# A two-block transformer kernel on one core: the beginning of the first attention is put in another order

## The chip, the cores and the metric

The kernel runs on one core of one Trainium2 chip. The metric is the device time of one execution of the whole program, in microseconds, lower is better; the number given for a kernel is the median of its runs. The engines of the core are TensorE (PE in the profile, with PEld for its weight loads), VectorE (DVE), ScalarE (ACT), GpSimd (POOL) and SyncE (SP), which issues most of the DMA transfers.

## The reference

The program is six sublayers in a row on x of 8 x 512 x 256 numbers in float32. The change lies in the second one alone, the first attention:

```python
x = x + 0.5 * _L0_ffn_ref(_layernorm(x), ...)      # experts that choose their tokens
x = x + _L0_attn_ref(_layernorm(x), ...)           # this attention
x = x + 0.5 * _L0_ffn_ref(_layernorm(x), ...)
x = x + 0.5 * _L1_ffn_ref(_layernorm(x), ...)      # 16 experts, 4 for each token
x = x + _L1_attn_ref(_layernorm(x), ...)
x = x + 0.5 * _L1_ffn_ref(_layernorm(x), ...)

def _L0_attn_ref(x, wq, wk, wv, in_proj_w, in_proj_b, out_w, out_b):   # b=8, m=512, d=256, 16 heads of 16
    q = _rope(x @ wq.T); k = _rope(x @ wk.T); v = _rope(x @ wv.T)
    qh = (q @ wqi.T + bqi).reshape(b, m, h, hd)     # and kh, vh likewise
    scores = jnp.einsum('bqhd,bkhd->bhqk', qh, kh) / jnp.sqrt(jnp.float32(hd))
    scores = jnp.where(causal, scores, -jnp.inf)
    attn = jax.nn.softmax(scores, axis=-1)
    o = jnp.einsum('bhqk,bkhd->bqhd', attn, vh).reshape(b, m, d)
    return o @ out_w.T + out_b
```

## The kernel before, in words

Each sublayer is a block of its own: all engines meet at a barrier, then run their own written list of instructions, and meet again at the end. They are kept in step by semaphores that the code names. The first attention is the function `attention0`; its buffers carry the tag b_ in the profile. It walks over 8 batches of 512 rows. A batch is 32 steps of scores (4 groups of heads, 8 steps each), and beside each step PE does a job for the batch after it: the normalised rows turned (x), the first products (q1, k1, v1), the rotation, the second products (q2, k2, v2), and the spreading of q and k over the array's rows (sq, sk). Since each batch prepares the next, the first batch's jobs stand ahead of the loop in a list of their own, BEFORE, and behind it 11 steps of scores (LEAD) that the loop is to be ahead by. This part, from the stage's barrier at 564 us to the first exponential at 657.7 us, is what the change rearranges.

Every matrix product is made of three (high times high, low times high, high times low parts, lines 60 to 62), so each operand is split: ACT copies the high part (x_hi, w_hi, r_hi), and DVE or GpSimd subtracts it (x_lo, w_lo, r_lo). The path of one of q, k, v ahead of the loop is: PE makes q1 in two halves, DVE multiplies each with cos and sin into `turn` (L2071, L2072), GpSimd adds the halves into r_f (`rotate`, L1963 and L1964), ACT copies r_hi, GpSimd subtracts r_lo (`low`, L1969), PE makes q2, ACT takes q_hi and DVE q_lo (L1904, L2076). The q1, q2, sq and other products share three PSUM banks (b_m_ps), taken in the order of the list, so a product waits until the one three places earlier has been taken out.

The statistics of a batch's rows are on DVE: `tile_stats` (L1994) on the loaded rows b_xs, `moments` (L1999 to L2005), `first_root` (L2008, L2009), three times `better_root` (L2012 to L2015, 4 numbers to a partition), and `normalise` (L2022), whose end lets PE turn the rows. In the run-up of scores PE makes one step into b_s_ps (L1770, L1775), and DVE takes its maxima (L2047) before PE may make the next.

The loads are issued by SP in a row on one queue: the rows, seven weights, the mask and placement constants (into the buffer `turn`), cos, sin, two biases, the rows again for the residual. All weights count on one semaphore, all constants on another, and PE begins only when the constants are converted and the first low parts of the weights exist:

```python
pe.wait_ge(wl_done, 1)
pe.wait_ge(c_done, 3)
for job in BEFORE[:-1]:
```

## Time and profile before

| | |
|---|---|
| median of 3 runs | 4223.28 us (4214.3 to 4228.52) |
| the profiled execution's own time | 4221.2 us |
| its span, first to last instruction | 4219.3 us |
| PE busy over the span | 3408.0 us, 81% |
| DVE, ACT, POOL busy | 57%, 48%, 29% |
| the first attention's run-up | 564 to 656 us |
| its batches | 656 to 1330 us |

The page's shares are means over six different stages. For a change that touches 92 us of 4219 they say little; what counts is which engine waits for which in these 92 us, and that is read from the timeline and the windows.

### The profile page before, as it was taken

Reading aid. Unit: us, or ns where it says so; the run is one execution under the profiler, and the core shown is the slowest. Engines: PE = TensorE matmul, PEld = TensorE weight load, DVE = VectorE, ACT = ScalarE, POOL = GpSimd, SP = SyncE. Lnnn points to the kernel's source line nnn. Section 1 sums busy time; section 2 is a strip of 40 time slices with the busy share of each in tenths; the row PEclk is TensorE's granted clock in tenths of the full one; section 3 lists DMA queues with packets and bytes.
Section 4 is the critical chain, followed back from the end, with each engine's and each line's share of the span. In section 5 each row is a group of like instructions: output and inputs, shape, how many; then the busy total and the mean of one; then the engine's idle time right before and its main releaser. Section 6 shows DMA issues by size and latency. Waiting matters only on the chain. (4 is left out here: it accounts for less than half of the span.)

```text
span 4219.3 us, 71315 instructions
## 1 busy us (share of the span) xinstructions
PE 3408.0 (81%) x23668; PEld 2582.5 (61%) x23669; DVE 2388.2 (57%) x4826; ACT 2007.5 (48%) x4064; POOL 1204.3 (29%) x1030
## 2 busy tenths in 40 slices
PE   4599948989897379982698699999999999369742
PEld 4499934555554369972597566656656665259732
DVE  4644446656664544437755576676576665775443
ACT  1566624444443266653444365565565555344310
POOL 2154321121211134532464022022112200246554
PEclk6699978999997589995799899999999999579976
DMA  3243220000002143424355301011001100435542
GB/s 124 92 108 89 34 63 6 17 17 26 17 16 96 42 131 81 89 32 140 104 167 151 130 26 31 3 30 31 24 9 31 32 6 1 145 106 169 159 126 86
DMA packets 209034, 293.92 MB, mean 70 GB/s; under 512 B 32992, under 2 KB 170208, under 8 KB 208480
## 3 DMA queue, kind: packets, MB, share of 16 engines
q1 hardware_dynamic: 155744, 176.32, 12.6%
q0 software_dynamic: 52992, 113.82, 11.5%
q8 instruction: 163, 2.67, 0.3%
q14 instruction: 135, 1.11, 0.1%
HBM read 193.20 MB, written 96.86 MB: 69 GB/s over the span
## 5 line engine op out<-in xcount | busy, mean ns | idle before, releaser
L2456 ACT ACTIVATE e_prob<-e_s_ps,e_small 128x512 f32<-128x512 f32 x512 | 346.9, 684 | 174.3 <-PE e_t_ps L2346 90.3
L2592 DVE TENSOR_REDUCE e_small<-e_s_ps 128x2 f32<-128x1024 f32 x256 | 313.1, 1224 | 137.7 <-PE e_s_ps L2333 130.3
L1864 ACT ACTIVATE b_pt<-b_t_ps 128x1024 f32<-128x1024 f32 (+3 forms) x256 | 180.8, 706 | 311.1 <-PE b_t_ps L1796 310.1
L2547 POOL TENSOR_TENSOR e_wide<-e_small,const 128x512 f32<-128x512 f32 x64 | 66.6, 1041 | 774.6 <-DVE e_small L2681 774.6
L2346 PE MATMUL e_t_ps<-const,e_prob 128*128 128x128 f32 x2048 | 270.0, 274 | 9.8 <-ACT e_pt L2445 6.1
L2367 PE MATMUL e_z_ps<-e_pt,e_v 128*64 128x512 f32 x1024 | 275.5, 617 | 0.4 <-DVE e_zf L2688 0.4
L2346 PEld LDWEIGHTS e_t_ps<-const,e_prob 128*128 128x128 f32 x2048 | 235.2, 141 | 56.5 <-issue 21.8
L2047 DVE TENSOR_REDUCE b_small<-b_s_ps 128x2 f32<-128x1024 f32 (+3 forms) x256 | 209.8, 820 | 84.9 <-PE b_s_ps L1775 80.8
L2598 DVE COPY e_pt<-e_t_ps 128x512 f32<-128x512 f32 x256 | 175.5, 685 | 70.4 <-PE e_t_ps L2346 64.6
L692 DVE TENSOR_TENSOR ae_h_lo<-ae_hid,ae_h_hi 128x512 fp32r<-128x512 f32 x128 | 88.7, 693 | 205.9 <-ACT ae_h_hi L639 183.8
L692 DVE TENSOR_TENSOR ce_h_lo<-ce_hid,ce_h_hi 128x512 fp32r<-128x512 f32 x128 | 88.6, 693 | 206.0 <-ACT ce_h_hi L639 182.8
L943 POOL DMA_INDIRECT f_xg<-xn_rows_dram,f_small x144 | 140.2, 974 | 154.7 <-DVE f_small L1366 69.1
L943 POOL DMA_INDIRECT d_xg<-xn_rows_dram,d_small x144 | 139.5, 969 | 155.9 <-DVE d_small L1366 69.2
L2333 PEld LDWEIGHTS e_s_ps<-e_k_hi,e_q_hi 64*128 64x128 f32 x512 | 47.7, 183 | 204.3 <-ACT e_prob L2456 148.0
L1770 PE MATMUL b_s_ps<-b_k_all,b_q_all 64*128 64x256 f32 (+3 forms) x512 | 110.5, 428 | 59.1 <-DVE b_small L2047 52.2
L539 POOL DMA_INDIRECT x_dram<-ae_y,a_idx x64 | 103.6, 1619 | 189.8 <-ACT ae_y L625 175.2
L539 POOL DMA_INDIRECT x_dram<-ce_y,c_idx x64 | 103.3, 1614 | 189.9 <-ACT ce_y L625 175.3
L952 POOL DMA_INDIRECT f_w_hi<-o_rows_dram,f_small x128 | 124.7, 975 | 113.9 <-DVE f_big L1457 53.7
L1963 POOL TENSOR_TENSOR b_r_f<-b_turn 128x512 f32<-128x512 f32 x24 | 30.9, 1287 | 440.1 <-DVE b_turn L2072 438.7
L2445 ACT ACTIVATE e_pt<-e_t_ps 128x512 f32<-128x512 f32 x256 | 153.5, 600 | 2.2 <-PE e_t_ps L2346 2.2
L62 PE MATMUL ce_o_ps<-ce_w_hi,ce_h_lo 128*128 128x256 f32 x512 | 144.9, 283 | 0.0
L62 PE MATMUL ae_o_ps<-ae_w_hi,ae_h_lo 128*128 128x256 f32 x512 | 144.9, 283 | 0.0
(779 smaller groups left out, 11223.6 us busy)
## 6 DMA issues: line engine op xcount, KB each, us to landing
o_rows_dram<-d_big SPq DMA_DIRECT2D x36, 512.0 KB
o_rows_dram<-f_big SPq DMA_DIRECT2D x36, 512.0 KB
ae_raw<-w_dram SPq DMA_DIRECT2D x16, 1024.0 KB
ce_raw<-w_dram SPq DMA_DIRECT2D x16, 1024.0 KB
d_big<-x_dram SPq DMA_DIRECT2D x16, 512.0 KB, 8.9
f_big<-x_dram SPq DMA_DIRECT2D x16, 512.0 KB, 9.2
d_raw<-m_dram SPq DMA_DIRECT2D x54, 128.0 KB, 3.4
f_raw<-m_dram SPq DMA_DIRECT2D x54, 128.0 KB, 3.4
```

The source lines that it names most:

```text
L62: return pe.matmul(out, a_lo, b_hi, start=False, stop=stop, skip_group_check=True)
L539: gp.indirect_dma_start(out=x_out, out_offset=bass.IndirectOffsetOnAxis(ap=idx[:, e, c:c + 1], axis=0), in_=y[:, g, t], in_offset=None, co ...
L692: dve.tensor_tensor(h_lo[:, n % RING], hid[:, n % 2], h_hi[:, n % RING].bitcast(F32), ALU.subtract).then_inc(hid_lo, 1)
L943: gp.indirect_dma_start(out=xg[:, j % BODY], out_offset=None, in_=xn_rows, in_offset=bass.IndirectOffsetOnAxis(ap=token_i[:, j:j + 1], axi ...
L1864: act.activation(pt[:, kt % 2, a, :, 0:width], t_ps[:, :, 0:width], ACT.Exp).then_inc(p_ready, 1)
L2047: dve.tensor_reduce(nm[:, o % 2, qt, 2 * a:2 * a + 2], s_ps[:, :, 0:(qt + 1) * P], AX.X, ALU.max, negate=True).then_inc(mx_ready, 1)
L2346: last = pe.transpose(t_ps[:, h, kt * P:(kt + 1) * P], prob[:, bank_of(s) + h, kt * P:(kt + 1) * P], ident)
L2367: last = pe.matmul(z_ps[rows, 0], v[:, pr // 4, kt, c:c + DK1], pt[:, buf, h, kt], start=(kt == 0), stop=(kt == QT - 1), skip_group_check= ...
L2445: act.activation(out, in_, ACT.Copy, scale=scale).then_inc(done, 1)
L2456: act.activation(prob[:, at], s_ps[:, at], ACT.Exp, bias=nmx[:, at:at + 1], accum_out=sums[:, buf, h * QT + s:h * QT + s + 1]).then_inc(p_ ...
L2592: dve.tensor_reduce(nmx[:, at:at + 2], s_ps[:, at:at + 2], AX.X, ALU.max, negate=True).then_inc(mx_ready, 1)
L2598: dve.tensor_copy(pt[:, buf, 1, :, s * P:(s + 1) * P], t_ps[:, 1].rearrange("p (k q) -> p k q", k=QT)).then_inc(pt_dve, 1)
```

## The change

1. SP issues the mask right behind the first three weights, and the residual's rows behind the second batch's rows. Weights have two semaphores, the mask one, cos and sin one, the biases one.
2. The zeroing of v (128x4096) and its column of ones go from DVE to GpSimd; the zeroing of nm_wide stays on DVE, later.
3. PE turns the first rows as soon as they are normalised; it waits for the low parts of the weights ahead of q1, and for the constants ahead of sq.
4. ACT copies w_hi of the first three weights and x_hi first, then the constants, then the other weights. DVE subtracts the first w_lo, then x_lo; the other w_lo, and the scaling of the bias, stand between q1 and k1.
5. DVE does the statistics of the second batch ahead of q1's rotation, its `better_root` and `normalise` between k1 and q2.
6. r_lo of the first q, k and v is subtracted on DVE and no longer on GpSimd (the new `low`).
7. The first step of scores stands right behind sq and sk of group 2; v2 stands beside steps 1 and 2, sq and sk of group 3 beside steps 4 and 5.

The core of the diff:

```diff
-        BEFORE += [(kind, 2, a) for kind in ("sq", "sk") for a in range(2)] + [("v2", 0), ("v2", 1)]
-        BEFORE += [(kind, 3, a) for kind in ("sq", "sk") for a in range(2)] + [("n", 3)]
+        BEFORE += [(kind, 2, a) for kind in ("sq", "sk") for a in range(2)]
+        BESIDE = {1: [("v2", 0)], 2: [("v2", 1)], 4: [("sq", 3, a) for a in range(2)], 5: [("sk", 3, a) for a in range(2)]}
+        BEFORE_SCORES = len(BEFORE)
+        BEFORE += [job for unit in sorted(BESIDE) for job in BESIDE[unit]] + [("n", 3)]
...
+            for n, w in enumerate((wq, wk, wv)):
+                weight(n, w, w_in[0])
+            sp.dma_start(given, mask).then_inc(given_in, 16)
+            for n, w in enumerate((wqi, wki, wvi, wo)):
+                weight(n + 3, w, w_in[1])
...
-            sp.dma_start(x_res[:], xv[0]).then_inc(xr_in, 16)
             sp.wait_ge(xn_ready, 1)
             sp.dma_start(xs[:], xv[1]).then_inc(xs_in, 16)
+            sp.dma_start(x_res[:], xv[0]).then_inc(xr_in, 16)
...
-            pe.wait_ge(wl_done, 1)
-            pe.wait_ge(c_done, 3)
-            for job in BEFORE[:-1]:
+            for job in BEFORE[:BEFORE_SCORES]:
+                if job == ("q1", 0):
+                    pe.wait_ge(wl_done, 1)
...
+                if job == ("sq", 2, 0):
+                    pe.wait_ge(c_done, 3)
                 do(job, None, 0)
             for unit in range(LEAD):
+                for job in BESIDE.get(unit, ()):
+                    do(job, None, 0)
...
+            gp.memset(v[:], 0.0).then_inc(gp_own, 1)
+            gp.wait_ge(gp_own, 1)
+            gp.memset(v[:, :, :, :, DK0:DK0 + 1], 1.0).then_inc(v_clear, 1)
             for kind in "qkv":
                 rotate(kind, 0, None)
-                low(kind, 0, None)
...
+            def low(n):
+                dve.wait_ge(r_hi_done, n + 1)
+                lo(r_lo[:], r_f[:], r_hi[:], r_lo_done)
...
             normalise(0, GT, None, True)
             dve.wait_ge(wh_done, 1)
             lo(w_lo[:, 0:3], raw[:, 0:3], w_hi[:, 0:3], wl_done)
+            for job in BEFORE[:2]:
+                do(job, None, 0)
+            dve.memset(nm_wide[:].bitcast(F32), 0.0)
+            tile_stats(1)
+            moments()
+            first_root()
+            dve.wait_ge(rope_in, 32)
```

VectorE's list at the stage's start, before:

```order
L2124 MEMSET b_v 128x4096
L2125 MEMSET b_v 128x128
L2126 MEMSET b_nm_wide 128x512
L1994 BN_STATS b_small<-b_xs 128x6 x4
...
L2022 TENSOR_SCALAR b_xn<-b_xs,b_small 128x256 x4
L2134 TENSOR_SCALAR b_small<-b_small 128x2
L1989 TENSOR_TENSOR b_w_lo<-b_pt,b_w_hi 128x1536
L2138 SCALAR_TENSOR_TENSOR b_w_lo<-b_pt,b_w_hi 128x512
L1989 TENSOR_TENSOR b_w_lo<-b_pt,b_w_hi 128x1536
L1989 TENSOR_TENSOR b_x_lo<-b_m_ps,b_x_hi 128x512 x2
L2071 TENSOR_TENSOR b_turn<-b_m_ps,b_cos 128x512
```

The same place in the changed kernel, on to the first rotations:

```order
L2011 BN_STATS b_small<-b_xs 128x6 x4
...
L2039 TENSOR_SCALAR b_xn<-b_xs,b_small 128x256 x4
L2006 TENSOR_TENSOR b_w_lo<-b_pt,b_w_hi 128x1536
L2006 TENSOR_TENSOR b_x_lo<-b_m_ps,b_x_hi 128x512 x2
L2156 MEMSET b_nm_wide 128x512
L2011 BN_STATS b_small<-b_xs 128x6 x4
...
L2088 TENSOR_TENSOR b_turn<-b_m_ps,b_cos 128x512
L2089 TENSOR_TENSOR b_turn<-b_m_ps,b_sin 128x512
L2165 SCALAR_TENSOR_TENSOR b_w_lo<-b_pt,b_w_hi 128x512
L2006 TENSOR_TENSOR b_w_lo<-b_pt,b_w_hi 128x1536
```

The zeroing has left the head of the list, x_lo stands behind one w_lo instead of three, and a second set of statistics stands ahead of the first rotation. GpSimd's list at the stage's start, before:

```order
L1963 TENSOR_TENSOR b_r_f<-b_turn 128x512
L1964 TENSOR_TENSOR b_r_f<-b_turn 128x512
L1969 TENSOR_TENSOR b_r_lo<-b_r_f,b_r_hi 128x1024
L1963 TENSOR_TENSOR b_r_f<-b_turn 128x512
L1964 TENSOR_TENSOR b_r_f<-b_turn 128x512
L1969 TENSOR_TENSOR b_r_lo<-b_r_f,b_r_hi 128x1024
```

And GpSimd's list now:

```order
L1994 MEMSET b_v 128x4096
L1996 MEMSET b_v 128x128
L1978 TENSOR_TENSOR b_r_f<-b_turn 128x512
L1979 TENSOR_TENSOR b_r_f<-b_turn 128x512
L1978 TENSOR_TENSOR b_r_f<-b_turn 128x512
L1979 TENSOR_TENSOR b_r_f<-b_turn 128x512
```

The subtraction is gone from its list ahead of the loop, the zeroing stands at its head. TensorE's list at the first steps of scores, before (two v2 products stand ahead of what is shown):

```order
L1703 MATMUL b_m_ps<-b_k_hi,b_place_c 128x512 x2
L1703 MATMUL b_m_ps<-b_k_lo,b_place_c 128x512 x2
L1770 MATMUL b_s_ps<-b_k_all,b_q_all 128x512 x2
L1775 MATMUL b_s_ps<-b_mask_b,b_ident_b 128x128 x4
L1770 MATMUL b_s_ps<-b_k_all,b_q_all 128x512 x2
L1775 MATMUL b_s_ps<-b_mask_b,b_ident_b 128x128 x4
```

And TensorE's list now, from sk of group 2 on:

```order
L1712 MATMUL b_m_ps<-b_k_hi,b_place_c 128x512 x2
L1712 MATMUL b_m_ps<-b_k_lo,b_place_c 128x512 x2
L1779 MATMUL b_s_ps<-b_k_all,b_q_all 128x512 x2
L1784 MATMUL b_s_ps<-b_mask_b,b_ident_b 128x128 x4
L60 MATMUL b_m_ps<-b_w_hi,b_r_hi 128x256
...
L62 MATMUL b_m_ps<-b_w_hi,b_r_lo 128x256
L1779 MATMUL b_s_ps<-b_k_all,b_q_all 128x512 x2
L1784 MATMUL b_s_ps<-b_mask_b,b_ident_b 128x128 x4
```

Step 0 of the scores now comes ahead of v2, whose 12 products stand between two steps.

## Rows read from the trace of the kernel before

**Rows 1.** Windows: us, busy PE, PEld, DVE, ACT, POOL, PEclk, DMA share, GB/s

```profile
584.70:612.00 27.30, 16.29 (x50) 12.43 (x50) 19.48 (x43) 4.66 (x7) 9.72 (x6) 0.75 0.00 1
633.90:656.00 22.10, 11.15 (x76) 6.11 (x74) 10.38 (x13) 2.22 (x4) 0.00 (x0) 0.54 0.00 1
656.00:1330.00 674.00, 609.71 (x5902) 374.09 (x5900) 401.79 (x741) 325.25 (x517) 121.56 (x71) 0.95 0.06 17
```

**Rows 2.** Timeline of the DMA queue (start, us), and landing times of b_xs

```profile
564.42 0.38 SPq L1657 DMA_DIRECT2D b_xs<-x_dram  x1
...
DMA to landing us min/median/max: 3.7/3.8/6.3
```

**Rows 3.** Timeline of the second attention's start: the same loads, its own stage

```profile
2384.56 0.36 SPq L2273 DMA_DIRECT2D e_xs<-x_dram  x1
...
2388.34 1.40 DVE L2615 BATCH_NORM_STATS2 e_small<-e_xs 128x6 f32<-128x256 f32 x4 [8.18 <-DMA e_xs<-x_dram]
...
2391.11 1.91 ACT L2445 ACTIVATE e_wq_hi<-e_pt 128x2048 fp32r<-128x2048 f32 x1 [17.95 <-DMA e_pt<-aq_dram]
```

**Rows 4.** Timeline of DVE, 565 to 576 us

```profile
565.36 3.47 DVE L2124 MEMSET b_v<- 128x4096 f32 x1 [16.83 <-PEq L437]
...
569.61 1.34 DVE L1994 BATCH_NORM_STATS2 b_small<-b_xs 128x6 f32<-128x256 f32 x4
...
571.53 0.17 DVE L2003 TENSOR_SCALAR b_small<-b_small 128x4 f32<-128x4 f32 x1
...
572.41 0.16 DVE L2012 TENSOR_TENSOR b_small<-b_small 128x4 f32<-128x4 f32 x1
...
574.80 1.38 DVE L2022 TENSOR_SCALAR b_xn<-b_xs,b_small 128x256 f32<-128x256 f32 x4
```

**Rows 5.** Timeline of all engines, 579 to 589 us

```profile
579.85 0.42 ACT L1855 ACTIVATE b_ident_b<-b_turn 128x256 bf16<-128x256 f32 x1 [29.57 <-DMA b_rows_b<-b_row_dram]
...
584.73 1.97 PE L1739 MATMUL b_m_ps<-const,b_xn 128*128 128x128 f32 x8 [37.46 <-DVE b_w_lo L1989]
...
585.42 1.75 DVE L1989 TENSOR_TENSOR b_w_lo<-b_pt,b_w_hi 128x1536 fp32r<-128x1536 f32 x1
...
588.52 0.77 PE L60 MATMUL b_m_ps<-b_x_hi,b_w_hi 128*128 128x512 f32 x1 [1.82 <-DVE b_x_lo L1989]
```

**Rows 6.** Timeline of all engines, 595 to 612 us

```profile
595.46 1.29 POOL L1963 TENSOR_TENSOR b_r_f<-b_turn 128x512 f32<-128x512 f32 x1 [37.79 <-DVE b_turn L2072]
...
599.21 2.35 POOL L1969 TENSOR_TENSOR b_r_lo<-b_r_f,b_r_hi 128x1024 fp32r<-128x1024 f32 x1 [1.23 <-ACT b_r_hi L1855]
...
601.66 0.77 PE L60 MATMUL b_m_ps<-b_r_hi,b_w_hi 128*128 128x512 f32 x1 [4.62 <-issue]
...
601.84 1.18 DVE L1999 TENSOR_TENSOR b_small<-b_small 128x4 f32<-128x4 f32 x1
...
607.77 3.52 DVE L2022 TENSOR_SCALAR b_xn<-b_xs,b_small 128x256 f32<-128x256 f32 x4
...
612.00 0.79 PE L60 MATMUL b_m_ps<-b_x_hi,b_w_hi 128*128 128x512 f32 x1 [4.54 <-DVE b_q_lo L2076]
```

**Rows 7.** Timeline of all engines, 619 to 640 us

```profile
619.39 0.49 PE L1703 MATMUL b_m_ps<-b_q_hi,b_place_c 32*128 32x512 f32 x2 [1.61 <-DVE b_k_lo L2076]
...
621.60 1.08 ACT L1855 ACTIVATE b_k_all<-b_m_ps 128x512 fp32r<-128x512 f32 x2 [0.39 <-PE b_m_ps L1703]
...
626.10 0.58 PE L60 MATMUL b_m_ps<-b_w_hi,b_r_hi 128*128 128x256 f32 x1 [4.50 <-POOL b_r_lo L1969]
...
633.91 0.50 PE L1770 MATMUL b_s_ps<-b_k_all,b_q_all 64*128 64x512 f32 x2
...
639.27 0.96 DVE L2047 TENSOR_REDUCE b_small<-b_s_ps 128x2 f32<-128x768 f32 x1 [1.02 <-PE b_s_ps L1775]
```

**Rows 8.** A group of GpSimd by form, and one DVE row of the timeline

```profile
L215 POOL TENSOR_SCALAR ar_xn<-ar_xs,ar_small 128x256 f32<-128x256 f32 x16 | 20.0, 1262 | 20.5 <-DVE ar_small L342 20.5
...
690.66 2.35 DVE L2057 CAST b_nm_wide<-b_small 128x32 fp32r<-128x32 f32 x1
```

More of the change, by code:

```diff
@@ L1929, in batch @@
                                     high(kind, b + 1, b)
-            act.wait_ge(c_in, 80)
+            act.wait_ge(w_in[0], 48)
+            copy(w_hi[:, 0:3], raw[:, 0:3], wh_done)
+            for job in BEFORE[:2]:
+                do(job, None, 0)
+            act.wait_ge(given_in, 16)
             copy(ident_b[:], given[:, 8:10], c_done)
@@ L1934, in _ @@
             copy(place_c[:], given[:, 0:8], c_done)
-            act.wait_ge(w_in, 16 * NW)
-            copy(w_hi[:, 0:3], raw[:, 0:3], wh_done)
+            act.wait_ge(w_in[1], 64)
             copy(w_hi[:, 3], raw[:, 3], wh_done, scale=SCALE)
             copy(w_hi[:, 4:NW], raw[:, 4:NW], wh_done)
-            for job in BEFORE[:-1]:
+            for job in BEFORE[2:]:
                 if job == ("q2", 0):
@@ L1947, in _ @@
                 do(job, None, 0)
-            do(("n", 3), None, 0)
             over_batches(act, batch)
@@ L2122, in batch @@
                             next_norm(s, b)
-            st.link(dve.memset(v[:], 0.0))
-            dve.memset(v[:, :, :, :, DK0:DK0 + 1], 1.0)
-            dve.memset(nm_wide[:].bitcast(F32), 0.0)
+            def low(n):
+                dve.wait_ge(r_hi_done, n + 1)
+                lo(r_lo[:], r_f[:], r_hi[:], r_lo_done)
             tile_stats(0)
@@ L2150, in _ @@
                     normalise(0, GT, None)
+                    dve.wait_ge(bias_ready, 1)
+                if job == ("v1", 1):
+                    low(1)
+                do(job, None, 0)
             for unit in range(LEAD):
+                for job in BESIDE.get(unit, ()):
+                    if job == ("v2", 0):
+                        low(2)
+                        dve.wait_ge(v_clear, 1)
+                    do(job, None, 0)
                 maximum(unit, unit // STEPS, unit // STEPS, unit % STEPS)
```

39 lines of the change are left out of this document (20 added, 19 removed).

## The prediction, as it was made before the changed kernel ran

> **What bounds the kernel now.** I took the windows first. Between the stage's barrier and its loop nothing is full: from 584.7 to 612 PE is busy 16.3 of 27.3 us, from 633.9 to 656 it is busy 11.2 of 22.1 and DVE 10.4 [rows 1]. So this part is a chain across engines, and a step taken out of the chain shortens the whole program, as long as the loop behind it does not wait for something else. The loop (656 to 1330 us) has PE busy 609.7 of 674 us [rows 1]. It needs no input from outside but rows that are loaded a batch ahead, so it should begin earlier by whatever the run-up saves and take as long as before.
>
> Then the timeline, for the chain's links. The reader is to see four waits in it. First: the rows are normalised at 574.80 + 1.38 = 576.18 [rows 4], but PE turns them only at 584.73, because ACT waited for all constants until 579.85 and PE for w_lo behind them [rows 5]. Second: PE waits for r_lo, which GpSimd subtracts in 2.35 us, until 601.66. Third: it waits for q_lo until 612.00, which stands on DVE behind the second batch's statistics and a normalisation that took 3.52 us instead of 1.38 [rows 6, 4]. Fourth: between the end of sk (621.60 + 0.6 for its first copy) and the first step of scores (633.91) lie v's r_lo, v2 and sq, sk of group 3 [rows 7].
>
> **The change, link by link.** All sums are in the profiled execution's own times (4221.2 us; the median of the three runs is 2.1 us above it).
>
> *Start.* The zeroing (3.47 us and two short ones, 565.36 to 569.61) leaves DVE [rows 4]. The statistics then start when the rows land. This trace doesn't show when that is, since they had landed by 569.61. The second attention's start shows it: issue at 2384.56, statistics at 2388.34, so 3.78 us, with weights queued behind as here [rows 3]. With the issue at 564.42 [rows 2] that is 568.20, 1.4 us earlier than 569.61. Statistics to the end of `normalise` took 576.18 - 569.61 = 6.57 us, so the rows are ready at 574.8. The first three weights are three quarters of a megabyte; in the second attention a whole megabyte behind the rows had landed 6.6 us after the rows' issue [rows 3], here 571.0. ACT's w_hi is done long before 574.8 and DVE's w_lo follows `normalise` while PE turns the rows. PE starts at 574.85 instead of 584.73: 9.9 us. From there to q1 I keep 588.52 - 584.73 = 3.8 us [rows 5]: q1 at 578.65.
>
> *To the rotation of q.* Before, 595.46 - 588.52 = 6.9 us [rows 5, 6]. Now DVE has the second batch's statistics ahead of q1. Its rows are issued at 574.8 and land 3.8 to 6.3 us later [rows 2]; the 6.3 can only be the load behind the full queue here, and one of the transfers ahead of it, the residual's rows, now comes behind. Still I take the late end, 581.1, since the rest of the queue is as long. Statistics and first root take 572.41 - 569.61 = 2.8 us [rows 4], so q1's two rotation pairs (1.3 us each) begin at 583.9 instead of the 581.6 at which the first half is there, and GpSimd starts at 586.6: 8.0 us after q1, a loss of 1.0 (with the early end, none).
>
> *To q2.* Before 601.66 - 595.46 = 6.2 us: two additions of 1.3, r_hi, and 2.35 for r_lo [rows 6]. Now r_lo is on DVE: 1024 elements at 1.75/1536 us [rows 5] are 1.2 us. But the other w_lo (1.75 and 0.6, both inputs in SBUF) now meet GpSimd's additions. The row at 601.84 shows what happens then: a 4-element subtraction on DVE took 1.18 us where its kind takes 0.16, with GpSimd at its addition [rows 6, 4]. The two engines take turns. DVE comes first here, so between 0 and 2.4 us go onto GpSimd's 2.5; I take all 2.4. Behind it DVE does k1's first pair (1.3) and r_lo (1.2): 2.5 + 2.4 + 2.6 = 7.5 us. q2 at 594.1, 7.6 earlier than 601.66.
>
> *To v1's second half.* Before 612.00 - 601.66 = 10.3. Now DVE does r_lo, k1's second pair (1.3), the three better roots (2.4, and up to 2.5 held up by the rotation of k), `normalise` (1.4, with no subtraction on GpSimd beside it: the 3.52 of [rows 6] goes), q_lo (0.75): 602.2, 9.8 earlier. *To sq*: before 619.39 - 612.00 = 7.4 [rows 6, 7]; r_lo of k now stands on DVE behind v1's pair, some 0.6 later than GpSimd had it. sq at 610.2: 9.2 earlier.
>
> *To the third step's maxima.* Before 639.27 - 619.39 = 19.9 us [rows 7]. Now, counted from sq: first copy of k_all 2.8, step 0 and its maxima 2.2 (together 5.0), r_lo of v 1.3, v2's first half 2.55 (of the 7.8 us from 626.10 to 633.91 some 2.7 are sq and sk, so 5.1 are both halves), step 1 0.95, second half 2.55, step 2 1.0: 13.4. That is 6.5 less. sq and sk of group 3 (1.0 us each) fit beside maxima of 0.96 and 0.69 with 0.4 over.
>
> Mask, semaphores and the later residual load cost nothing: the constants are needed at sq, 30 us later, and the residual at the end of the first batch. If that cover were gone, the three copies of the constants on ACT would cost their time, 0.42 us for the first [rows 5] and an estimated 1.6 for all by their widths.
>
> **Sum:** 9.2 + 6.5 - 0.4 = 15.3 us, 4221.2 to 4205.9, that is 0.36%; against the median of 4223.3, 4208.
>
> **The zeroing on GpSimd** has no row. Bounds: DVE does it in 3.47 us [rows 4]; at the pace of GpSimd's subtraction (2.35 us for 1024 [rows 6]) 9.4 us; at that of its slowest form (1262 ns for 256 [rows 8]) 20.2 us. It matters through DVE: the row at 690.66 shows a 32-element copy on DVE taking 2.35 us, exactly GpSimd's subtraction, and `normalise` in [rows 6] likewise. If the zeroing holds DVE up in that way, the first to meet it is L2003, 1.9 us into the statistics, at 570.1. Up to 4.5 us it is then free. Zeroing reads nothing and computes nothing, so I take it near DVE's 3.5.
>
> The Trainium skill ("SBUF — State Buffer", Who interferes with whom) says that DVE instructions in a two-port mode (`copy`, `cast`, `tensor_scalar`) are held up by any GpSimd instruction, those with two SBUF inputs only by one that reads SBUF. By that rule L2003 would be held up and the small additions not; the held-up cast and subtraction above agree with it. "GPSIMD Engine Reference" (Engine selection) calls GpSimd roughly line-rate for one input; 4096 elements would by it be an estimated 3.4 us at that page's clock of 1.2 GHz, and the sum above would stand.
>
> **Rivals.**
> - *The zeroing blocks the statistics.* Nothing but the missing row speaks for or against it. At 9.4 us it ends at 575.0 instead of 570.1: 4.9 us later, a gain of 10.4 and 4213. At 20.2 us the 15.7 us of delay eat the whole gain: 4223. Chance 0.13.
> - *The run-up gives back.* v2 stands in a loop in which PE and DVE already wait for each other, in turn. If r_lo of v, v2, its addition into v (0.7) and the maxima all come one behind the other in steps 1 and 2, 1.3 us more go in each, and the held-up roots and roughly 1.5 us of late rows come on top: gain 11, 4212. Chance 0.12.
> - *Less is lost than I count.* The w_lo slip between the additions (2.4), the rows land early (1.0), and PE gets its full clock in the run-up, which was 0.54 from 633.9 to 656 [rows 1]; a full-clock step would save 0.4 us. Gain 18 to 22, 4200 to 4203. Chance 0.15.
> - *Slower: the loop gets a lower clock.* It was granted 0.95 over 674 us with PE busy 609.7 [rows 1]. Only if another rhythm at the loop's start lowered it to 0.907 would it lose the 28 us at which the program is slower by 0.3% (609.7 x (0.95/0.907 - 1) = 29). The loop's list is the same, which speaks against it. Time from 4236. Chance 0.02.
>
> The forecast itself (gain 12.7 to 18) has 0.58.
>
> **Numbers.** 0.3% is 12.7 us, about what a measurement of this kernel can tell from no change; the forecast lies just beyond it. Faster by more: nine tenths of the forecast (0.52), the third rival (0.15), little of the first two (0.03): 0.70. Slower 0.02. Within: 0.28. The range takes the second and third rival and most of the first, and 2 to 5 us for a median of few runs (4214 to 4228 before): 4198 to 4218.
>
> **What would show it.** PE's first turn of rows at 575, q1 at 579, first step of scores near 613, first exponential near 642 instead of 657.7. GpSimd's zeroing over before 570. GpSimd's first addition starting or ending late beside w_lo. The loop as long as before (674 us). I am wrong if the statistics' small instructions stretch to microseconds, if DVE waits for the second rows past 581, or if the steps of scores beside v2 take longer than 4 us each.

## The result, and the profile after

| kernel | median | lowest to highest | runs |
|---|---|---|---|
| before, same chip | 4219.37 us | 4210.24 to 4228.52 | 10 |
| after | 4204.73 us | 4198.28 to 4213.81 | 10 |
| before, second comparison | 4231.29 us | 4225.63 to 4240.19 | 15 |
| after, second comparison | 4217.03 us | 4212.46 to 4225.74 | 10 |

The ratio of after to before is 0.9967, with a 95% interval of 0.9958 to 0.9977, in the first comparison and 0.9967 (0.9957 to 0.9976) in the second: 14.6 and 14.3 us. The forecast was 15.3 us and 4208.

The profiled execution took 4201.23 us. The first lines of its page:

```profile
span 4199.4 us, 71317 instructions
PE 3408.9 (81%) x23668; PEld 2583.1 (62%) x23669; DVE 2387.9 (57%) x4827; ACT 2008.3 (48%) x4064; POOL 1202.7 (29%) x1029
```

Over a span of 4.2 ms the page shows little of such a change. The windows do. These are of the kernel after, cut where the phases end: from the first load to the first exponential (the run-up), from there to the next stage's first load (the loop), and the loop's first batch (to the first store of y). Columns: us, busy PE, PEld, DVE, ACT, POOL, PEclk, DMA share, GB/s.

```profile
564.58:638.40 73.82, 41.00 (x194) 27.91 (x194) 48.09 (x100) 18.05 (x26) 13.15 (x8) 0.66 0.22 75
638.40:1317.28 678.88, 609.07 (x5920) 374.06 (x5920) 404.69 (x745) 325.75 (x518) 121.57 (x71) 0.96 0.06 18
638.40:758.30 119.90, 111.26 (x1052) 68.59 (x1054) 74.23 (x132) 61.23 (x96) 26.84 (x16) 0.97 0.02 6
```

The same cut in the kernel before:

```profile
564.42:657.66 93.24, 43.37 (x194) 30.49 (x194) 48.68 (x99) 18.06 (x26) 14.57 (x9) 0.63 0.17 60
657.66:1340.50 682.84, 612.28 (x5920) 376.94 (x5920) 404.04 (x745) 325.60 (x518) 121.56 (x71) 0.95 0.06 18
```

The run-up fell from 93.24 to 73.82 us, 19.4 less, with the same number of products; the loop is 4.0 us shorter; what follows it is 3.3 us longer (2882.12 against 2878.80), and the stage began 0.2 us later. That makes 19.9 us between the two spans (4219.3 and 4199.4; the two executions took 4221.20 and 4201.23). But the medians differ by 14.6. A program of 4.2 ms has executions 10 us apart, so one pair of them doesn't settle five microseconds. What the run-up itself differs by between executions is the first thing to be learned below.

The timeline of the kernel after, all engines, along the chain:

```profile
564.59 3.51 POOL L1994 MEMSET b_v<- 128x4096 f32 x1 [6.83 <-POOLq L437]
568.48 1.41 DVE L2011 BATCH_NORM_STATS2 b_small<-b_xs 128x6 f32<-128x256 f32 x4 [19.86 <-DMA b_xs<-x_dram]
571.64 1.48 ACT L1868 ACTIVATE b_w_hi<-b_pt 128x1536 fp32r<-128x1536 f32 x1 [21.28 <-DMA b_pt<-wv_dram]
573.74 1.38 DVE L2039 TENSOR_SCALAR b_xn<-b_xs,b_small 128x256 f32<-128x256 f32 x4
575.17 1.97 PE L1748 MATMUL b_m_ps<-const,b_xn 128*128 128x128 f32 x8 [27.82 <-DVE b_xn L2039]
...
580.06 1.41 DVE L2011 BATCH_NORM_STATS2 b_small<-b_xs 128x6 f32<-128x256 f32 x4 [1.02 <-DMA b_xs<-x_dram]
...
585.56 1.56 POOL L1978 TENSOR_TENSOR b_r_f<-b_turn 128x512 f32<-128x512 f32 x1 [17.09 <-DVE b_turn L2089]
585.92 2.82 DVE L2006 TENSOR_TENSOR b_w_lo<-b_pt,b_w_hi 128x1536 fp32r<-128x1536 f32 x1
587.09 2.77 POOL L1979 TENSOR_TENSOR b_r_f<-b_turn 128x512 f32<-128x512 f32 x1
588.66 1.22 DVE L2169 TENSOR_SCALAR b_small<-b_small 128x2 f32<-128x2 f32 x1
...
592.42 0.76 PE L60 MATMUL b_m_ps<-b_r_hi,b_w_hi 128*128 128x512 f32 x1 [6.50 <-issue]
597.80 1.38 DVE L2039 TENSOR_SCALAR b_xn<-b_xs,b_small 128x256 f32<-128x256 f32 x4
599.90 0.50 PE L60 MATMUL b_m_ps<-b_x_hi,b_w_hi 128*128 128x512 f32 x1 [0.26 <-DVE b_q_lo L2093]
```

The reader is to see five things. The zeroing has its row: 3.51 us for 4096 elements on GpSimd, over before the rows have landed. Ahead of PE's first turn stands DVE's `normalise` and nothing else (before: w_lo, which stood behind the constants [rows 5]). DVE waits for the second rows, 1.02 us, until 580.06. GpSimd's two additions (585.56 to 589.86) and DVE's w_lo (585.92 to 588.74) lie on top of each other and both engines are stretched: the second addition takes 2.77 and w_lo 2.82 us where they take 1.3 and 1.75 alone [rows 5, 6], and the scaling of two numbers that DVE does next takes 1.22. And `normalise` takes 1.38 us, not the 3.52 of [rows 6].

### The profile page after: what moved, and what is told of

Same layout as the page of the kernel before. It is cut to its first block and busy times, and to the rows that moved or that the text cites. A ratio compares the mean times of both kernels' runs of the same rounds, so it can differ in the third digit from the quotient of the medians.

```text
span 4199.4 us, 71317 instructions
## 1 busy us (share of the span) xinstructions
PE 3408.9 (81%) x23668; PEld 2583.1 (62%) x23669; DVE 2387.9 (57%) x4827; ACT 2008.3 (48%) x4064; POOL 1202.7 (29%) x1029
## 5 line engine op out<-in xcount | busy, mean ns | idle before, releaser
L2064 DVE TENSOR_REDUCE b_small<-b_s_ps 128x2 f32<-128x1024 f32 (+3 forms) x256 | 209.7, 819 | 84.0 <-PE b_s_ps L1784 79.7
```

Of the source, the lines that this page charges most:

```text
L2064: dve.tensor_reduce(nm[:, o % 2, qt, 2 * a:2 * a + 2], s_ps[:, :, 0:(qt + 1) * P], AX.X, ALU.max, negate=True).then_inc(mx_ready, 1)
```

## The experiments

Each kernel is the one after with one part undone or altered. The times below are read from one profiled execution of each, in us behind the stage's first load, so that they don't depend on what came before the stage. "sq" is the start of the first products that place q's halves, "third maxima" that of the third step's maxima (L2064, 128x768).

| kernel | first turn | q1 | q2 | sq | third maxima | run-up | loop |
|---|---|---|---|---|---|---|---|
| before | 20.31 | 24.10 | 37.24 | 54.97 | 74.85 | 93.24 | 682.84 |
| before, second execution | 19.02 | 22.81 | 35.39 | 49.82 | 68.97 | 87.36 | 682.37 |
| after | 10.59 | 14.07 | 27.84 | 43.05 | 56.41 | 73.82 | 678.88 |
| after, second execution | 10.57 | 14.04 | 28.01 | 43.23 | 56.73 | 74.03 | 682.98 |
| e1, zeroing on DVE | 11.22 | 14.70 | 28.07 | 43.31 | 55.71 | 73.14 | 691.86 |
| e2, v2 before the scores | 10.57 | 14.04 | 28.14 | 43.35 | 60.53 | 78.91 | 688.53 |
| e3, r_lo on GpSimd | 10.60 | 14.07 | 29.15 | 43.28 | 56.68 | 74.09 | 685.63 |
| e4, late gate | 18.73 | 22.21 | 36.03 | 51.23 | 64.37 | 81.78 | 685.49 |
| e5, statistics late | 10.55 | 14.03 | 26.93 | 46.55 | 60.04 | 77.45 | 682.78 |
| e6, zeroing three times | 14.91 | 18.38 | 32.21 | 47.41 | 60.55 | 77.95 | 685.49 |
| e7, roots beside the scores | 10.61 | 14.08 | 27.46 | 40.71 | 53.85 | 71.57 | 695.52 |
| e8, w_lo early | 10.55 | 14.02 | 27.89 | 43.11 | 56.61 | 74.93 | 685.56 |
| e9, best of these | 10.81 | 14.29 | 25.37 | 39.70 | 53.20 | 71.19 | 688.94 |
| e10, e9 with PE kept busy | 10.60 | 14.08 | 26.14 | 39.43 | 52.57 | 70.96 | 677.42 |

The two executions of the kernel after agree within 0.3 us at every point of the run-up, those of the kernel before do not (93.24 and 87.36, see below), and the loops of one kernel differ by up to 4 us. So a difference of a microsecond between two single traces can be the kernel or PE's clock. Whole-program times of e1 to e8 are single executions, each beside one of the kernel before on the same chip (e1 to e4: 4218.25 us; e5 to e8: 4232.29). Executions of one kernel lie up to 18 us apart, so these differences show nothing of a few microseconds.

### e4: the gate in front of the first turn

```
+            pe.wait_ge(wl_done, 1)
+            pe.wait_ge(c_done, 3)
             for job in BEFORE[:BEFORE_SCORES]:
-                if job == ("q1", 0):
-                    pe.wait_ge(wl_done, 1)
```

and on ACT the constants' copies stand first again, behind waits for all of their loads. The loads keep their new order, the statistics their new place.

> The changed kernel with its first gate put back: ACT waits for the mask, cos and sin, and the biases before its first copy, copies constants first and weights then, and PE waits for the first w_lo and the constants before it turns any rows. SP's order, DVE's order and the rest are as changed. My reading (the gate was worth the 9.6 us by which PE's first turn came earlier): PE turns the first rows at about 584 us, and since the second batch's statistics are then over before q1 (their 1.3 us delay of q's rotation goes), run-up 81 to 83. Rival (the later links absorb it, because DVE's queue and not PE's start sets them): run-up 78 or less.

```profile
579.15 0.42 ACT L1868 ACTIVATE b_ident_b<-b_turn 128x256 bf16<-128x256 f32 x1 [27.98 <-DMA b_rows_b<-b_row_dram]
582.22 1.76 DVE L2006 TENSOR_TENSOR b_w_lo<-b_pt,b_w_hi 128x1536 fp32r<-128x1536 f32 x1 [6.37 <-ACT b_w_hi L1868]
584.03 1.97 PE L1748 MATMUL b_m_ps<-const,b_xn 128*128 128x128 f32 x8 [35.87 <-DVE b_w_lo L2006]
```

The chain of the kernel before is back, row for row: constants land, ACT copies, DVE splits, PE turns. The first turn comes at 18.73, 8.1 us later, and it stays so: 8.2 at q2 and at sq, 8.0 at the end of the run-up (81.78). Whole program 4212.32, 5.9 under before. So the gate, PE's wait together with the order of ACT's copies behind it, was worth 8.0 us, and nothing behind it hid any of it.

### e2: v2 before the first scores

```
-        BESIDE = {1: [("v2", 0)], 2: [("v2", 1)], 4: [("sq", 3, a) for a in range(2)], 5: [("sk", 3, a) for a in range(2)]}
+        BESIDE = {0: [("v2", 0), ("v2", 1)] + [(kind, 3, a) for kind in ("sq", "sk") for a in range(2)]}
```

> The changed kernel with v2 and the sq, sk of group 3 all ahead of the first step of scores, as before the change. My reading (these products fit into the waits between PE and DVE in the steps): the third step's maxima come some 6 us later after sq of group 2 than in the changed kernel (13.4 us from sq to those maxima there), run-up 79 to 80.5. Rival (the steps beside v2 gave most of it back): run-up 76 or less.

The run-up is 78.91, 5.1 us longer, a little less than the 79 to 80.5 expected: 3.8 between sq and the third step's maxima (17.18 against 13.36), where some 6 were expected, 0.3 ahead of sq and 1.0 behind the maxima. There PE's granted clock was 0.50 in the next 5 us, as in the kernel before, and 0.99 in the kernel after. Whole program 4211.22, 7.0 under before. The new order of v2, sq, sk and the first scores is worth 4 to 5 us, the 1.0 by way of the clock included.

### e5: the second batch's statistics late

```
-            tile_stats(1)
-            moments()
-            first_root()
             dve.wait_ge(rope_in, 32)
 ...
                 if job == ("q2", 0):
+                    tile_stats(1)
+                    moments()
+                    first_root()
                     for _ in range(3):
                         better_root()
```

> The changed kernel with the second batch's statistics, moments and first root at their old place behind k1, not ahead of q1's rotation. The run-up from the stage's first load to the first exponential was 93.2 us in the kernel before and 73.8 in the changed one. My reading (ahead of q1 DVE had 1.3 us too little time for them, behind k1 it has none at all, and there they meet GpSimd's additions): q's rotation 1.3 us earlier, q_lo about 1 us later than in the changed kernel, run-up 74.5 to 76. Rival (they only move within one queue, so what they hold up ahead of q1 they hold up later): run-up 73.4 to 74.2.

q2 comes 0.9 us earlier, since DVE no longer waits for the second rows. q_lo, the end of this part of the chain, comes 1.04 us later than in the kernel after, as expected. But the run-up is 77.45, 3.6 us longer, more than either theory allowed. The other 2.4 lie in k2, where PE ran at the lower of its two levels, 1.2 GHz: the two halves of k leave PE 2.5 us apart,

```profile
607.39 0.69 ACT L1917 ACTIVATE b_k_hi<-b_m_ps,b_small 128x512 fp32r<-128x512 f32 x1 [8.82 <-PE b_m_ps L62]
...
609.93 0.69 ACT L1917 ACTIVATE b_k_hi<-b_m_ps,b_small 128x512 fp32r<-128x512 f32 x1 [1.85 <-PE b_m_ps L62]
```

and 1.36 us apart in the kernel after (604.58 and 605.94). PE had waited 3.19 us for q_lo ahead of v1's second half (0.26 in the kernel after) and 1.29 ahead of k2 (1.31). It looks as if the longer wait was paid twice, once as the wait and once as the half clock behind it, but that is read from one trace of each. Whole program 4217.95, 14.3 under before.

### e3: r_lo on GpSimd again

```
             for kind in "qkv":
                 rotate(kind, 0, None)
+                low(kind, 0, None)
```

on GpSimd, and DVE's three `low` of the first batch left out.

> The changed kernel with r_lo subtracted on GpSimd (2.35 us each) as before the change. My reading (the move to DVE saves 1.1 us on q's link, and little on k's and v's, where GpSimd had time and DVE had a queue): run-up 74.5 to 76. Rival (r_lo on DVE costs more than it saves, since DVE is the engine that everything queues on in this part): run-up 73.5 or less.

q2 comes 1.31 us later, of which 1.13 are the difference of 2.35 and 1.22 us for the subtraction. At sq 0.23 are left of it, and at the end 0.27; the expected loss didn't come. `normalise` took 1.38 us here too, with the subtraction for k on GpSimd's list: GpSimd began it at 600.92, when `normalise` (598.17) was over. So in this order it isn't the move of r_lo that keeps the two apart. Until sq the chain runs over DVE (roots, `normalise`, q_lo), and DVE got back the 1.2 us that PE lost. Whole program 4205.25, 13.0 under before. The move of r_lo, which took room in the working of the prediction, is worth a quarter of a microsecond at the end. That holds for the new order alone: with v2 ahead of the scores (e2 and the kernel before) PE reaches v2 5.8 us behind sq with r_lo on DVE, and 6.7 and 7.2 with it on GpSimd.

### e1: the zeroing back on DVE

```
-            gp.memset(v[:], 0.0).then_inc(gp_own, 1)
-            gp.wait_ge(gp_own, 1)
-            gp.memset(v[:, :, :, :, DK0:DK0 + 1], 1.0).then_inc(v_clear, 1)
 ...
+            st.link(dve.memset(v[:], 0.0))
+            dve.memset(v[:, :, :, :, DK0:DK0 + 1], 1.0).then_inc(v_clear, 1)
             tile_stats(0)
```

> The changed kernel with the zeroing of v and its ones back at the head of VectorE's list; all else as changed. Read in the profile: the run-up from the stage's first load to the first exponential, 93.2 us in the kernel before and 73.8 in the changed one. My reading (the run-up is one chain, and the zeroing counts only for what it holds the statistics back past the rows' landing): zeroing 3.47 + 0.17 us from about 565.4, so statistics at 569.1 instead of 568.5 and a run-up of 74.4 to 75.0. Rival (the zeroing on GpSimd has a hidden cost of its own through the port that both engines share): the run-up gets shorter, 73.0 or less.

The first turn comes 0.63 us later, but DVE catches up where it waits for the second rows anyway: 0.23 at q2, 0.26 at sq. The run-up, 73.14, isn't longer but 0.7 shorter, outside both ranges. That comes between sq and the third maxima, where PE's granted clock was higher (first the kernel after, then e1):

```profile
607.63:620.99 13.36, 9.28 (x50) 6.51 (x50) 4.88 (x5) 3.12 (x5) 0.00 (x0) 0.62 0.00 0
607.96:620.36 12.40, 8.32 (x50) 5.96 (x50) 4.88 (x5) 3.11 (x5) 0.00 (x0) 0.72 0.00 0
```

The same 50 products took 0.96 us less; the zeroing, over by then in both, has no part in it that a row shows. Whole program 4210.33, 7.9 under before. With the rows landing 3.9 us behind their issue and DVE's zeroing taking 3.47, moving it is worth nothing at the end.

### e6: does zeroing on GpSimd hold DVE up?

```
-            gp.memset(v[:], 0.0).then_inc(gp_own, 1)
-            gp.wait_ge(gp_own, 1)
+            for n in range(3):
+                gp.memset(v[:], 0.0).then_inc(gp_own, 1)
+                gp.wait_ge(gp_own, n + 1)
```

The kernel after can't answer this, since its zeroing is over before the statistics begin. Here v is zeroed three times, so that the last two lie beside them.

> The changed kernel with GpSimd zeroing v three times in a row instead of once (3.51 us each, so until 575.2 instead of 568.2). Nothing needs v before the scores. Reading A (a zeroing on GpSimd holds up DVE's tensor_scalar, as the subtraction of GpSimd held up a 32-element copy for 2.35 us): the first tensor_scalar of the statistics, 2 us behind their start, waits for the end of a zeroing, and PE's first turn of rows comes 3.5 to 5 us later than the 10.6 us behind the stage's first load that the changed kernel has. Reading B (an instruction that reads nothing holds up nobody): PE's first turn stays at 10.6 us, run-up at 73.8.

```profile
564.90 10.65 POOL L1995 MEMSET b_v<- 128x4096 f32 x3 [6.76 <-POOLq L437]
...
570.58 0.16 DVE L2020 TENSOR_TENSOR b_small<-b_small 128x4 f32<-128x4 f32 x1
570.78 1.22 DVE L2021 TENSOR_SCALAR b_small<-b_small 128x4 f32<-128x4 f32 x1
570.86 1.15 DVE L2022 TENSOR_SCALAR b_small<-b_small 128x4 f32<-128x4 f32 x1
572.04 3.51 POOL L1995 MEMSET b_v<- 128x4096 f32 x1
572.06 0.16 DVE L2023 SCALAR_TENSOR_TENSOR b_small<-b_small 128x4 f32<-128x4 f32 x1
572.26 3.31 DVE L2026 TENSOR_SCALAR b_small<-b_small 128x4 int32<-128x4 int32 x1
575.60 0.34 DVE L2027 TENSOR_SCALAR b_small<-b_small 128x4 int32<-128x4 int32 x1
```

It does. (The first row is all three zeroings merged, the one at 572.04 the third of them.) The second zeroing ends at about 572.0 and the third at 575.55. Two instructions with four elements and a scalar took 1.22 and 1.15 us, both until 572.0, and the next of that kind, behind a two-tensor one that got in at once, took 3.31 us, to 575.57. Sums and products of two tensors in SBUF took their 0.16 us throughout. The first turn comes 4.3 us later, and at the end of the run-up 4.1 are left (77.95; whole program 4215.80, 16.5 under before). This is what the prediction's first rival described; the part it had wrong is only the length, 3.51 us instead of 9.4 or 20.2.

The Trainium skill ("SBUF — State Buffer", Who interferes with whom) makes this distinction: DVE's two-port modes wait for any GpSimd instruction, two SBUF inputs only for one that reads SBUF. The zeroing reads nothing, and the rows above agree with both halves of it.

### The kernel before once more

It was profiled a second time, without an edit.

> The kernel before once more, for a second trace. Its run-up should be 93.2 us again within 0.5. What it is for is the loop behind it (from the first exponential to the next stage's first load), which took 682.8 us in the first trace, and 678.9 to 695.5 us in the changed kernel and its eight variants so far. Reading A (the loop gives part of the gain back: behind the shorter run-up TensorE is granted its full clock later, so its first batch takes 123 to 125 us in most of the variants and 118.6 here): 118 to 120 us for the first batch, loop 681 to 684. Reading B (the first batch scatters from run to run whatever stands ahead of it): 122 us or more is as likely.

This is the most instructive miss of the study. The run-up took 87.36 us, not 93.2. 1.3 us of it are the constants: their first copy on ACT stands at 578.68, 14.13 us behind the first load, against 15.43. Of the rest 0.6 us arise before q2, 3.3 between q2 and sq (14.43 us against 17.73) and 0.7 in the first steps of scores. Here is the place at which [rows 6] has `normalise` at 3.52 us:

```profile
606.06 1.38 DVE L2022 TENSOR_SCALAR b_xn<-b_xs,b_small 128x256 f32<-128x256 f32 x4
...
607.07 2.62 POOL L1969 TENSOR_TENSOR b_r_lo<-b_r_f,b_r_hi 128x1024 fp32r<-128x1024 f32 x1 [4.54 <-ACT b_r_hi L1855]
607.36 1.40 DVE L2076 SCALAR_TENSOR_TENSOR b_q_lo<-b_m_ps,b_small,b_q_hi 128x512 fp32r<-128x512 f32 x2
608.15 0.50 PE L60 MATMUL b_m_ps<-b_x_hi,b_w_hi 128*128 128x512 f32 x1 [1.47 <-DVE b_q_lo L2076]
```

DVE came to the shared port first, by 1.0 us. `normalise` took 1.38 us and GpSimd's subtraction 0.27 us more than alone. In the first trace the two began within 0.06 us of each other (607.77 and 607.83), GpSimd kept its 2.34 us, and DVE paid 2.1: the first of the four instructions of `normalise` took 2.55 us. By the recorded starts DVE was the earlier one there as well, so at such a distance they don't tell who had the port. PE, left waiting, began v1's second half at the lower clock (0.79 us for the first product [rows 6], 0.50 here). What set the order is upstream, and it is PE's clock. From q2's first product to the second half of q leaving PE (ACT's second q_hi), first trace and second:

```profile
601.66:606.12 4.46, 4.46 (x13) 3.60 (x14) 4.12 (x14) 0.70 (x2) 2.51 (x2) 0.66 0.01 4
599.94:605.36 5.42, 5.42 (x13) 4.28 (x14) 4.91 (x19) 0.69 (x1) 2.52 (x2) 0.52 0.02 3
```

In the first trace PE was granted 0.66 and done 0.96 us sooner. ACT took q_hi and then r_hi of k that much sooner, and GpSimd began its subtraction 6.17 us behind q2 instead of 7.13, which is just where `normalise` begins in both (6.11 and 6.12). The quicker PE made the slower run-up.

So the run-up of the kernel before is not one number: two executions lie 5.9 us apart, and the largest part of it hangs on where GpSimd's subtraction meets `normalise`. The kernel after has no GpSimd subtraction there, and its two traces agree within 0.2 us at the end of the run-up.

### The kernel after once more

> The changed kernel once more, timed and with a second trace. Run-up 73.8 us within 0.7. Its first batch took 119.9 us in the first trace. Reading A (see the run of the kernel before): 123 to 125 us this time, and the gain over the whole program some 5 us smaller than the 19.4 us of the run-up, 14 to 15 us. Reading B: first batches of both kernels scatter alike, and the gain over the whole program nears 19 us.

The run-up is 74.03, as expected. The first batch took 120.8 us and the kernel before's second execution 120.0 (the first ones 119.9 and 118.6). A loop that gives back what the run-up won would have shown there. It isn't there: the difference of the run-ups of these two executions is 13.3 us, that of the medians 14.3. (The two executions themselves are 17.0 apart, 4230.29 and 4213.26, with loops of 682.4 and 683.0; the other 4 us lie behind this stage.) The 14.3 falls into the 14 to 15 of Reading A, but not for its reason, a long first batch: it comes of the shorter run-up of the kernel before.

### e7, e8, e9: towards a better version

e7 moves what of the second batch's normalisation stands in front of q_lo to behind the maxima of steps 5 to 10:

```
                 if job == ("q2", 0):
-                    for _ in range(3):
-                        better_root()
-                    normalise(0, GT, None)
 ...
+                if unit in (5, 6, 8):
+                    better_root()
+                if unit == 9:
+                    normalise(0, 2, None)
+                if unit == 10:
+                    normalise(2, GT, None)
```

> The changed kernel with the second batch's three better roots and its normalisation moved from between k1 and q2 to beside steps 5 to 10 of the scores, where DVE waits for PE about 1 us in each step. My reading (q_lo then comes 3 us earlier, but behind it the second half of q2 becomes what DVE waits for, which PE finishes at 597.8 us, so only about 1 us reaches k's r_lo and sq): run-up 72.3 to 73.4. Rival (the whole 3.8 us of the moved work and the waits inside it come off the chain): run-up 68 to 70.5.

The run-up is 71.57, 2.25 us shorter, between the two expected ranges. Whole program 4222.25, 10.0 under before, with a loop of 695.52 us.

e8 does the other weights' copies on ACT ahead of the constants, and their w_lo on DVE ahead of the second statistics, away from GpSimd's additions.

```
+            act.wait_ge(w_in[1], 64)
+            copy(w_hi[:, 3], raw[:, 3], wh_done, scale=SCALE)
+            copy(w_hi[:, 4:NW], raw[:, 4:NW], wh_done)
             act.wait_ge(given_in, 16)
```

> The changed kernel with the other w_lo (1.75 and 0.6 us on DVE) taken out of q's rotation: ACT copies those weights ahead of the constants, DVE subtracts them ahead of the second batch's statistics. In the changed kernel GpSimd's two additions took 4.3 us beside them instead of 2.55. My reading: the additions take 2.55 us again, but the statistics end 1.5 us later and so do q's rotations, so 0.3 us are left: run-up 73.2 to 74. Rival (the engines' taking turns costs more than the two long rows show, the small instructions behind included): run-up 72 or less.

```profile
580.82 1.75 DVE L2006 TENSOR_TENSOR b_w_lo<-b_pt,b_w_hi 128x1536 fp32r<-128x1536 f32 x1
587.99 1.26 POOL L1978 TENSOR_TENSOR b_r_f<-b_turn 128x512 f32<-128x512 f32 x1 [18.96 <-DVE b_turn L2089]
```

The collision is gone, 1.75 and 1.26 us as if alone, and q2 isn't earlier (27.89 against 27.84): the 2.4 us of w_lo now stand ahead of the statistics on DVE, and GpSimd starts 1.9 later (22.86 against 20.98). The run-up, 74.93, is 1.1 longer, outside both ranges; 0.9 of it come behind the third maxima, in steps whose work is the same, where PE's granted clock was 0.71 in the next 5 us instead of 0.99. Whole program 4218.10, 14.2 under before. Here a collision that both engines share cost no more than the same work in a row.

e9 puts both together and takes the second statistics out of the chain: `tile_stats` stands between q1 and k1, `moments` and `first_root` beside steps 3 and 4 of the scores, and the rest as in e7.

> The changed kernel with the other w_lo ahead of q's rotation (ACT copies those weights ahead of the constants), and the second batch's statistics out of the chain: bn_stats behind q1's rotation, the moments and roots beside steps 3 to 8 of the scores and the normalisation beside 9 and 10. My reading (the two edits of the earlier runs that gave 2.2 and, alone, nothing add up to more, since the early w_lo was cancelled only by the statistics standing behind it): q2 25 us behind the stage's first load instead of 27.8, run-up 69.5 to 71.5; over the whole program 0.998 to 1.0 of the changed kernel. Rival (q2's second half or the k branch on PE and ACT is the limit, not DVE): run-up 72 or more.

The run-up is 71.19 and q2 at 25.37, both as expected: 2.6 us less than after. The whole program is at 4216.50 us (median of 5, 4211.22 to 4217.71), ratio to before 0.9964 (0.9949 to 0.9978): not to be told from the kernel after on the same chip. Its first batch took 123.2 us.

### e10: e9 with PE kept busy

```
+                for _ in range({6: 2, 7: 2, 8: 3, 9: 3, 10: 3}.get(unit, 0)):
+                    pe.matmul(t_ps[:, 0], w_hi[:, 0, 0:P], x_hi[:, 0], start=True, stop=True)
```

Thirteen products of 128x512, whose result nobody reads, fill PE's waits for the maxima in steps 6 to 10.

> The previous kernel with useless products on TensorE between the steps 6 to 10 of the scores, 13 of 128x512 in all, into a PSUM bank that the loop overwrites; the output is unchanged. They fill waits of 0.8 to 1.4 us in which PE has nothing to do. Reading A (PE's half clock at the loop's start comes of its idling in the run-up): granted clock in the 20 us ahead of the first exponential 0.9 or more instead of 0.5, first batch 117 to 119 us, run-up no longer, 4 to 6 us less in all. Rival (the clock comes up when it does, whatever PE did): first batch as in the previous run within 1 us and the run-up 0.5 to 2 us longer.

The windows of 5 us ahead of the loop and of its first 5 us. First e9:

```profile
621.30:626.30 5.00, 2.76 (x28) 1.49 (x22) 3.84 (x18) 1.45 (x3) 0.00 (x0) 0.71 0.00 0
626.30:631.30 5.00, 2.06 (x12) 1.04 (x12) 3.44 (x9) 0.00 (x0) 0.00 (x0) 0.50 0.00 0
631.30:636.30 5.00, 4.13 (x26) 2.42 (x26) 3.33 (x7) 1.88 (x2) 0.00 (x0) 0.50 0.17 56
636.30:641.30 5.00, 5.00 (x26) 2.96 (x26) 1.29 (x2) 3.52 (x5) 0.00 (x0) 0.50 0.15 52
```

and e10:

```profile
620.53:625.53 5.00, 3.70 (x25) 1.90 (x21) 3.26 (x14) 1.08 (x2) 0.00 (x0) 0.60 0.00 0
625.53:630.53 5.00, 5.00 (x18) 2.59 (x19) 2.89 (x9) 0.00 (x0) 0.00 (x0) 0.50 0.01 3
630.53:635.53 5.00, 4.31 (x32) 2.47 (x33) 3.81 (x7) 1.88 (x3) 0.00 (x0) 0.87 0.06 11
635.53:640.53 5.00, 4.02 (x42) 2.53 (x44) 2.67 (x5) 3.94 (x7) 0.00 (x0) 1.00 0.27 93
```

The clock fell here too, so my expectation of at least 0.9 over the last 20 us is missed (0.74; e9 0.67). But it is back at its upper level when the loop begins, and PE did 42 products in the loop's first 5 us where e9 did 26. The first batch took 118.4 us instead of 123.2, the loop 677.42 instead of 688.94, and the run-up is no longer (70.96). The whole program: 4207.32 us (median of 5, 4202.05 to 4216.84), ratio to before 0.9949 (0.9933 to 0.9965). That is 9.2 us under e9 and 9.7 under the kernel after on the same chip, but the intervals of the ratios overlap. Four of its five executions lie below all ten of the kernel after. It is the best version I have; that it beats the kernel before by about half a percent is shown, that it beats the kernel after is likely and not shown.

## Why the prediction was right

**The mechanism** is the one forecast: a chain across engines, out of which links were taken, and a loop behind it that neither gave back nor added anything that two executions of each kernel agree on.

**The links**, in us behind the stage's first load, as said and as measured:

| point | said | measured |
|---|---|---|
| first turn | 10.4 | 10.59 |
| q1 | 14.2 | 14.07 |
| rotation of q on GpSimd | 22.2 | 20.98 |
| q2 | 29.7 | 27.84 |
| v1's second half | 37.8 | 35.32 |
| sq | 45.8 | 43.05 |
| first exponential | 77.9 | 73.82 |

- *Start.* Right within 0.2 us; so was the landing of the first rows, taken from the second attention [rows 3] (3.90 us, said 3.78).
- *To the rotation of q.* Mis-sized by 1.1: I took the late end, 6.3 us, for the second rows. They were there 4.91 us after their issue (575.15 to 580.06).
- *To q2.* Said 7.5, measured 6.9 (585.56 to 592.42). The collision of w_lo with the additions came as told, with 4.3 us for the two additions where I had 4.9.
- *To v1's second half and sq.* Said 8.1 and 8.0, measured 7.5 and 7.7. (The terms given for the first add up to 8.35, not 8.1.)
- *From sq to the third maxima.* Said 13.4, measured 13.36, and in that exactness there is luck. v2 began 6.9 us behind sq where the sum has 6.3, at a granted clock near half; its second half and the step behind it took 2.6 us where the sum has 3.55, at nearly the full one. In e1, with another clock, the same link took 12.40. The change of order that e2 undoes is 3.8 of the 6.5 us gained here; against e2 the kernel before also has its r_lo on GpSimd (0.95 us from sq to v2) and a lower clock (0.65 against 0.75).
- *From there to the first exponential.* The sum has it 0.4 longer than before; it was 1.0 shorter (17.41 against 18.39), the largest miss of all links. sq and sk of group 3 fitted in, and PE ran the steps behind the third maxima at its upper level where the kernel before ran them at the lower one (before, then after):

```profile
639.27:644.30 5.03, 2.18 (x16) 1.27 (x18) 2.61 (x3) 0.00 (x0) 0.00 (x0) 0.50 0.00 0
620.99:626.00 5.01, 2.92 (x26) 1.50 (x26) 3.13 (x5) 2.17 (x4) 0.00 (x0) 0.99 0.00 0
```

  The prediction had this in its third rival, as a full-clock step that saves 0.4 us, and not in its sum.
- *The zeroing.* 3.51 us, said "near 3.5"; threshold 4.5. The estimate of 3.4 from the Trainium skill ("GPSIMD Engine Reference", Engine selection) agrees with that row. e6 shows that the rival was real and only short of length.
- *The loop.* "As long as before": 678.9 and 683.0 against 682.8 and 682.4.

**What failed, and why the sum held all the same.** Two errors nearly cancel, and that is luck. The links are 4 us quicker than the sum has them, so that against the trace I worked from the run-up gained 19.4 us, in the third rival's range of 18 to 22. But that trace was itself on the long side, 5.9 us above the second one. I had its 3.52 us for `normalise` [rows 6] as a cost that the kernel before always pays and the change takes away; the second execution paid 1.38. Against that one the gain is 13.3 to 13.5 us. The medians' 14.6 and 14.3 lie between 13.3 and 19.4, as they should if other executions go one way or the other. How many go which way I can't say: only two of the kernel before were traced.

**Which part of the change did it.** Undone one at a time, at the end of the run-up: the gate 8.0 us, the order of scores and v2 5.1, the early statistics 3.6 (1.0 as a link, 2.4 as half clock), r_lo on DVE 0.3, the zeroing -0.7. They sum to 16.3, inside the 13.3 to 19.4, but they needn't add up: r_lo is worth 0.3 in the new order and about 1 us between sq and v2 in the old one, the -0.7 and 1.0 of the 5.1 are PE's clock, and the order of the loads wasn't undone by itself. The prediction's 9.2 for everything up to sq measured 11.9 against the first execution of the kernel before and 6.8 against the second; its 6.5 from there to the third maxima 6.5 and 5.8; its loss of 0.4 behind them was a gain of 1.0 against both.

**The rivals.** The zeroing blocks the statistics: mechanism shown in e6, but not at 3.51 us. The run-up gives back: not seen, the steps took 13.36 us. Less is lost than counted: true of the run-up and hidden by the reference point. The loop gets a lower clock: the loop of the kernel after was granted 0.96 in the first trace, before 0.95, and isn't longer; it is seen in variants, below.

**What stays open.** The loops of the variants are 677.4 to 695.5 us long, without an order that I can read from their edits. But there is an order in PE's clock at the loop's start. By the clock granted in the loop's first 15 us all fourteen traces fall into four groups, and the first batch follows them:

| granted clock, first 15 us | kernels | first batch |
|---|---|---|
| 1.00 | e10 | 118.4 us |
| 0.83 to 0.85 | before and after, twice each; e5 | 118.4 to 120.8 |
| 0.63 to 0.64 | e3, e4, e6, e8, e9 | 123.0 to 123.3 |
| 0.53 to 0.54 | e1, e2, e7 | 124.5 to 124.9 |

The kernel after, then e1:

```profile
638.40:653.40 15.00, 14.59 (x115) 8.59 (x116) 6.96 (x13) 7.98 (x12) 0.54 (x1) 0.85 0.01 1
637.79:652.79 15.00, 15.00 (x86) 8.39 (x86) 3.55 (x6) 7.00 (x10) 0.00 (x0) 0.53 0.00 0
```

In these 15 us PE did 115 products in the one and 86 in the other, and a low clock at the loop's start goes with a first batch that is 3 to 6 us longer. That is more than e7 and e9 win in the run-up (2 to 3 us), and likely one reason why the whole program shows nothing of them. For three variants at least, it isn't the work of the last steps that sets it: e3, e4 and e6 do there what the kernel after does, in the same time from the third maxima on within 0.02 us, and yet began the loop at 0.63 to 0.64 where the kernel after had 0.85 and 0.83. Whether the earlier course of the run-up or chance of the execution does isn't told by one trace each. e10 speaks for the former, with intervals that overlap. The other seven batches took 559.0 to 571.0 us, and this table doesn't explain them.

## What to carry to other kernels

Before one counts a stretched row as a cost that a change removes, one should ask what stretched it: where two engines come to a shared port at nearly the same time, engines upstream can decide which waits, and the row can be 1.4 or 3.5 us in the same program. A second trace of the same kernel is then worth more than a finer sum over the first. In a run-up that is a chain, look first for waits on more than the instruction needs (a semaphore that several loads count into, one copy behind all constants): that single gate was worth 8 of some 15 us, and moving a 3.5 us memset or a subtraction to another engine next to nothing, since the next wait took it in. And where a run-up leaves PE's clock matters to the loop behind it: at the lower level, 1.2 GHz, the first batch took 3 to 6 us longer, and the one variant that kept PE busy in the last steps (e10) began its loop at the upper one.

## What the runs showed of the hardware

- A zeroing of 128x4096 f32 takes 3.51 us on GpSimd and 3.47 on DVE, while a 128x256 `tensor_scalar` takes GpSimd 1262 ns [rows 8] and DVE 0.40 us (each of the four instructions of `normalise`), and a subtraction of 1024 elements 2.35 us [rows 6] and 1.22. I had not expected the same engine to be a match for DVE in one and half or a third as quick in the others.
- A GpSimd zeroing holds up DVE's `tensor_scalar` of four elements until its end (3.31 us in e6) and lets DVE's two-tensor operations through at 0.16 us. Between two zeroings that follow each other the waiting DVE instructions get in (at 572.0 in e6).
- The same two instructions share the port very differently: DVE 1.38 us for `normalise` and GpSimd 2.62 for its subtraction where DVE began 1.0 us earlier, 3.52 and 2.34 where both began within 0.06 us, from the same program.
- PE's clock fell to half and rose again within the run-up of every kernel, and where it was when the loop began differed between kernels and executions. With thirteen products that nobody reads it was back in time, in the one trace there is.
